# Second expert stage of a mixture-of-experts block: the order of the superblocks, and what each waits for

## The diff under test

An expert's 1024 slots are four quarters of 256. A superblock was the lower or the upper half; now it is the two outer quarters (even block) or the two middle ones (odd block). The second stage takes the outer blocks of experts 0 to 6 first, then their middle blocks, then both blocks of expert 7. Part 2 places and sends its second choices like parts 0 and 1 do, so that the first 48 dispatches are parts 0 to 2 complete; the 16 of part 3 are issued inside the expert stage, ahead of the scatters. The outer block of expert e waits for 48 dispatches if the counts say that the first three parts fill both outer quarters (at least 256 first choices, at least 256 second choices, and at most 768 first choices in all), and for 64 if not: `needs` writes the number to wait for, and SyncE loads it into a register. Output rows and the sums' ring now live in buffers of the attention stage that are free by then.

```diff
+ENDS = E - 1
+EDGE = CAP // 4
-ORDER = (..., tuple(range(NSB)))
+ORDER = (..., tuple(range(0, LATE, 2)) + tuple(range(1, LATE, 2)) + tuple(range(LATE, NSB)))
+EARLY_SENT = 6 * (NT // 4)
...
+            def needs(self, dve, ch):
+                totals = self.choice_totals()
+                dve.wait_ge(counts_done, 5)
+                ch.then(dve.tensor_scalar(need[:], totals[0:1, 0, :, 0], float(EDGE), 1.0, ALU.is_lt, ALU.mult))
+                ch.then(dve.scalar_tensor_tensor(need[:], totals[0:1, 1, :, 0], float(EDGE), need[:], ALU.is_lt, ALU.max))
+                ch.then(dve.scalar_tensor_tensor(need[:], totals[0:1, 0, :, 1], float(CAP - EDGE), need[:], ALU.is_gt, ALU.max))
+                dve.tensor_scalar(need_i[:], need[:], 16.0 * (K * NT - EARLY_SENT) / 4, 16.0 * EARLY_SENT / 4, ALU.mult, ALU.add).then_inc(needs_known, 1)
...
             def counts(self, pe, part):
...
                 if part == 3:
+                    last = nc.tensor.matmul(self.choice_totals(), ones_bf[:], self.before[:, part, :, :, 0::PT], start=True, stop=True)
                 last.then_inc(counts_done, 1)
...
             def place_steps(self, dve, ch, part):
...
-                tiles = lambda qs, k: self.place[:, k, PT * qs.start:PT * qs.stop].rearrange("p (q j) -> p q j", j=PT)
-                dve.tensor_tensor(tiles(own, 0), row[:, 0:1], outside[:, 0:1], ALU.add).then_inc(firsts_placed, 1)
-                if n:
-                    dve.tensor_tensor(tiles(late, 1), row[:, 1:1 + n], outside[:, 1:1 + n], ALU.add).then_inc(seconds_placed, 1)
+                dve.tensor_tensor(self.place[:, :, PT * part:PT * part + PT], row[:], outside[:], ALU.add).then_inc(placed, 1)
...
+            def dispatch_early(self, gp):
                 gp.wait_ge(last_marked, 1)
                 gp.wait_ge(xs_cleared, 16 * NSB)
                 gp.wait_ge(yt_cleared, 16 * 3 * NG)
-                for part in range(2):
-                    gp.wait_ge(seconds_placed, part + 1)
-                    send(2 * part, part, 1)
-                    gp.wait_ge(firsts_placed, part + 1)
-                    send(2 * part + 1, part, 0)
-                for part in range(2, 4):
-                    gp.wait_ge(firsts_placed, part + 1)
-                    send(2 + part, part, 0)
-                gp.wait_ge(seconds_placed, 3)
-                for part in range(2, 4):
-                    send(4 + part, part, 1)
+                for part in range(3):
+                    gp.wait_ge(placed, part + 1)
+                    self.send(gp, 2 * part, part, 1)
+                    self.send(gp, 2 * part + 1, part, 0)
+
+            def dispatch_late(self, gp):
+                gp.wait_ge(placed, 4)
+                self.send(gp, 6, 3, 0)
+                self.send(gp, 7, 3, 1)
...
-                self.y_sb = y_rows_out if f == 0 else new("y_sb", [P, YG, GT, C])
+                self.y_sb = y_rows_out if f == 0 else gather.yg[:].rearrange("p b k t c -> p (b k) t c")
                 if f == 1:
-                    self.ring = new("ring", [P, RING, GT, C])
+                    self.ring = route1.xns[:].rearrange("p g t c -> p (g t c)")[:, 0:RING * GT * C].rearrange("p (r t c) -> p r t c", r=RING, c=C)
...
             def sync_rows(self, sp):
-                for u in range(4):
-                    sp.wait_ge(sent_in[u], landings(K * NT - 4 + u))
+                def slot_rows(block):
+                    e, middle = divmod(block, 2)
+                    quarters = xs_dram[bass.ds(e * CAP, CAP), :].rearrange("(a p t) c -> p a t c", a=4, p=P)
+                    return quarters[:, 1:3] if middle else quarters[:, 0:4:3]
+
+                sp.wait_ge(needs_known, 1)
                 for s in range(NSB):
+                    if s < ENDS:
+                        e = self.order[s] // 2
+                        sent = sp.value_load(need_i[0:1, e:e + 1], min_val=16 * EARLY_SENT // 4, max_val=16 * K * NT // 4)
+                        for u in range(4):
+                            sp.wait_ge(sent_in[u], sent)
+                    elif s == ENDS:
+                        for u in range(4):
+                            sp.wait_ge(sent_in[u], landings(K * NT - 4 + u))
                     if s >= XG:
                         sp.wait_ge(y_ready, NSB + s - XG + 1)
                         sp.wait_ge(targets_known, s - XG + 1)
-                    sp.dma_start(self.xg[:, s % XG], token_rows(xs_dram, s * SEQ)).then_inc(slot_rows_in[s % XG], 16)
+                    sp.dma_start(self.xg[:, s % XG].rearrange("p (a t) c -> p a t c", a=2), slot_rows(self.order[s])).then_inc(slot_rows_in[s % XG], 16)
...
                 else:
-                    pe.wait_ge(sent_in[3], landings(K * NT - GT - 1))
+                    pe.wait_ge(sent_in[3], landings(EARLY_SENT - GT - 1))
                     for _ in range(WARM):
                         nc.tensor.transpose(bank[7][:, 0:P], ident[:], ident[:])
...
                     else:
+                        route1.dispatch_late(gp)
                         experts.scatter(gp)
```

More of the change, by code:

```diff
@@ L54 @@
 UPPER = 3
-ORDER = (tuple(range(NSB - 2 * UPPER)) + tuple(range(NSB - 2 * UPPER, NSB, 2)) + tuple(range(NSB - 2 * UPPER + 1, NSB, 2)), tuple(range(NSB)))
+ENDS = E - 1
+EDGE = CAP // 4
+ORDER = (tuple(range(NSB - 2 * UPPER)) + tuple(range(NSB - 2 * UPPER, NSB, 2)) + tuple(range(NSB - 2 * UPPER + 1, NSB, 2)),
+         tuple(range(0, LATE, 2)) + tuple(range(1, LATE, 2)) + tuple(range(LATE, NSB)))
+EARLY_SENT = 6 * (NT // 4)
 HEADS, HD = 16, 8
@@ L187, in macaron @@
         target = sb("target", [P, E * NCH], I32)
+        need = sb("need", [1, E])
+        need_i = sb("need_i", [1, E], I32)
         psum = ctx.enter_context(nc.psum_tensor("psum", [P, 8, 512], F32))
@@ L221, in macaron @@
         picked = sem("picked")
-        firsts_placed = sem("firsts_placed")
-        seconds_placed = sem("seconds_placed")
+        placed = sem("placed")
         row_marked = sem("row_marked")
@@ L226, in macaron @@
         sent_in = sems("sent_in", 4)
+        needs_known = sem("needs_known")
         counts_done = sem("counts_done")
@@ L363, in macaron, with __init__ @@
         class Route:
-            def __init__(self, f, front):
+            def __init__(self, f, front, rows_home=None):
                 self.f = f
+                kept = lambda name, shape, dt=F32: scoped(rows_home or front, f"{name}_{f}", shape, dt)
+                if f == 1:
+                    self.place = kept("place", [P, K, NT], I32)
+                self.xb = XB if f == 0 else NG
+                self.xns = kept("xns", [P, self.xb, GT, C if f == 0 else XW])
                 new = lambda name, shape, dt=F32: scoped(front, f"{name}_{f}", shape, dt)
@@ L375, in __init__ @@
                     self.choice = new("choice", [P, K * NT, E], BF16)
-                self.xb = XB if f == 0 else NG
-                self.xns = new("xns", [P, self.xb, GT, C if f == 0 else XW])
                 self.xT = new("xT", [P, 2, SEQ])
@@ L382, in __init__ @@
                     self.before = new("before", [P, 4, K, E, 1 + PT], BF16)
[L383 to L387, removed]
+                    self.prod = new("prod", [P, 3, PT, E])
+                    self.rank = new("rank", [P, 3, PT])
+                    self.first_row = new("first_row", [P, K, PT])
+                    self.row = new("row", [P, K, PT])
+                    self.outside = new("outside", [P, K, PT])
                     self.share = new("share", [P, E, PT])
-                    self.place = new("place", [P, K, NT], I32)
             def open(self, stage):
@@ L699, in tiles_of, with count_bank, choice_totals @@
                 return slice(GT * PARTS[self.f][part], GT * PARTS[self.f][part + 1])
+            def count_bank(self):
+                return psum[:, 4:6].rearrange("p b (t c) -> p (b t) c", t=2)[:, 0:3, C + HEADS:C + HEADS + PT * E].rearrange("p g (e j) -> p g e j", j=PT)
             @staticmethod
[L702 to L712, removed]
+            def choice_totals():
+                return psum[:, 5, 256 + C + HEADS:256 + C + HEADS + 2 * K * E].rearrange("p (k e u) -> p k e u", e=E, u=2)
@@ L714, in counts @@
             def counts(self, pe, part):
                 pe.wait_ge(picked, part + 1)
[L721 to L728, removed]
@@ L729, in counts @@
-                last = nc.tensor.matmul(firsts, ones_bf[:], above(own, 0), start=False, stop=True)
-                if n:
[L731 to L736, removed]
+                to = self.count_bank()
@@ new lines, in counts @@
+                bits = lambda k: self.pick[:, part, k, :, 1:]
+                above = lambda k: self.before[:, part, k, :, 0:PT]
+                firsts, full, seconds = to[:, 0], to[:, 1], to[:, 2]
+                nc.tensor.matmul(firsts, tri[:], bits(0), start=True, stop=False)
+                nc.tensor.matmul(firsts, ones_bf[:], above(0), start=False, stop=True)
+                nc.tensor.matmul(seconds, tri[:], bits(1), start=True, stop=False)
```

(52 more changed lines are left out.)

## The program it belongs to

```python
x = x + 0.5 * ffn(layernorm(x))        # 8 x 512 tokens of 128 features
x = x + linear_attention(layernorm(x))
x = x + 0.5 * ffn(layernorm(x))        # the change acts here

def ffn(x, wg, w1, b1, w2, b2):        # E = 8 experts, K = 2 choices
    N = 4096
    capacity = K * N // E              # 1024 slots for each expert
    xt = x.reshape(N, 128)
    scores = softmax(xt @ wg)
    topv, topi = top_k(scores, K)
    topv = topv / sum(topv)
    # all first choices are counted before all second choices
    flat = one_hot(topi.T, E).reshape(K * N, E)
    pos = sum((cumsum(flat, axis=0) - 1) * flat, axis=-1)
    valid = pos < capacity             # later rows are dropped
    disp = zeros(E, capacity, 128).at[topi, pos].add(xt)
    h = relu(disp @ w1 + b1)           # hidden size 512
    y = h @ w2 + b2
    return sum(topv * valid * y[topi, pos])
```

## The kernel as it stood

| what | value |
|---|---|
| median of 3 runs | 490.11 us (490.04 to 492.04) |
| the profiled execution's own time | 486.39 us |
| its span | 484.6 us |
| mean granted TensorE clock | 0.859 of full |
| busy share of the span: PE | 71% |
| DVE | 73% |
| ACT | 49% |
| POOL | 56% |
| dispatches, 64 | 62.1 us busy, 970 ns each, from 256.6 to 341.7 us |
| scatters of the second stage, 64 | 69.5 us busy, 1,085 ns each |

### Its profile

One profiled execution on the slowest core, in us unless ns is written; L12 is line 12 of the kernel. 1 busy time (PEld: TensorE's weight loads), 2 busy tenths in 40 slices (PEclk: granted clock), 3 DMA queues, 4 the chain that ended last, 5 costly groups with the idle time before them and its releaser, 6 DMA issues. The chain is left out here.

```text
span 484.6 us, 6027 instructions
## 1 busy us (share of the span) xinstructions
PE 345.1 (71%) x1710; PEld 282.4 (58%) x1710; DVE 353.3 (73%) x1084; ACT 236.6 (49%) x431; POOL 271.2 (56%) x302
## 2 busy tenths in 40 slices
PE   7923589999999636788878864000889999999400
PEld 6902268888888424576767753000768888888300
DVE  6799289988888545788889887200178999999584
ACT  3588156766766323454464642200166666776200
POOL 8000777666661566666567666777205766666720
PEclk9999999999999956777778795555799999999855
DMA  8930315666664521111111111111502332211499
GB/s 245 353 119 1 104 50 168 204 203 223 222 216 151 160 58 43 43 44 44 40 45 55 49 56 50 55 61 55 169 3 78 92 93 82 81 63 39 136 335 292
DMA packets 45216, 55.48 MB, mean 114 GB/s; under 512 B 6694, under 2 KB 28736, under 8 KB 45184
## 3 DMA queue, kind: packets, MB, share of 16 engines
q1 hardware_dynamic: 32304, 35.40, 22.2%
q0 software_dynamic: 8512, 17.60, 12.9%
q10 hardware_dynamic: 4368, 2.10, 1.5%
HBM read 25.98 MB, written 29.10 MB: 114 GB/s over the span
## 5 line engine op out<-in xcount | busy, mean ns | idle before, releaser
L1104 ACT ACTIVATE hf<-psum,bcol 128x512 f32<-128x512 f32 x128 | 88.5, 691 | 65.4 <-PE psum L1041 62.3
L1010 POOL DMA_INDIRECT xg<-xn_dram,gidx x64 | 66.9, 1045 | 67.4 <-POOLq L1671 38.0
L996 POOL DMA_INDIRECT yt_dram<-y_sb,target x64 | 69.5, 1085 | 52.5 <-DVE y_sb L1157 33.9
L1141 DVE TENSOR_TENSOR hl<-hf,hh 128x512 fp32r<-128x512 f32 x128 | 88.1, 698 | 5.9 <-ACT hh L1106 3.1
L1250 POOL DMA_INDIRECT yg<-y_dram,slot x64 | 61.7, 964 | 47.6 <-DMA yg<-y_dram,slot 30.3
L838 POOL DMA_INDIRECT xs_dram<-xns,place x64 | 62.1, 970 | 24.3 <-DMA xs_dram<-xns,place 14.4
L1130 DVE TENSOR_TENSOR xl<-psum,xh 128x512 fp32r<-128x512 f32 x32 | 21.9, 684 | 50.8 <-ACT xh L1089 50.8
L1037 PE MATMUL psum<-xh,wres 128*128 128x512 f32 x128 | 53.7, 420 | 3.9 <-ACT xh L1089 3.9
L1052 PE MATMUL psum<-hh,wres 128*128 128x512 f32 x128 | 52.5, 410 | 0.0
L1041 PE MATMUL psum<-xl,wres 128*128 128x512 f32 x128 | 51.3, 401 | 0.8 <-DVE xl L1130 0.7
L1038 PE MATMUL psum<-xh,wres 128*128 128x512 f32 x128 | 51.1, 399 | 0.0
(11 more groups left out here) (239 smaller groups left out, 747.6 us busy)
## 6 DMA issues: line engine op xcount, KB each, us to landing
yt_dram<-zeros SPq DMA_DIRECT2D x24, 256.0 KB, 3.5
ring<-yt_dram SPq DMA_DIRECT2D x24, 256.0 KB, 5.3
xs_dram<-zeros SPq DMA_DIRECT2D x16, 288.0 KB, 2.8
xg<-xs_dram SPq DMA_DIRECT2D x16, 288.0 KB, 2.8
wexp_raw<-in_L_ffn_w SPq DMA_DIRECT2D x16, 256.0 KB, 6.3
y_dram<-y_rows_out SPq DMA_DIRECT2D x16, 256.0 KB, 2.4
x_sb<-in_L_attn_x SPq DMA_DIRECT2D x8, 256.0 KB, 3.7
xn_dram<-xns SPq DMA_DIRECT2D x8, 256.0 KB, 6.3
```

The lines of the kernel that those rows point to most:

```text
L996: gp.indirect_dma_start(out=yt_dram, out_offset=bass.IndirectOffsetOnAxis(ap=target[:, j:j + 1], axis=0), in_=self.y_sb[:, s % YG, t], in_ ...
L1010: gp.indirect_dma_start(out=self.xg[:, s % 4, t], out_offset=None, in_=xn_dram, in_offset=bass.IndirectOffsetOnAxis(ap=gidx[:, j:j + 1], a ...
L1104: one = nc.scalar.activation(self.hf[:, c], bank[1 + c][:], ACT.Relu, bias=bcol[:, at:at + 1])
L1141: dve.tensor_tensor(self.hl[:, s % 2, c], self.hf[:, c], self.hh[:, s % 2, c].bitcast(F32), ALU.subtract).then_inc(hl_ready[c], 1)
```

## A guess before measuring

The prediction took GpSimd's dispatches to bound the kernel where the change acts, the other engines waiting. It summed 490.1 - 20.3 (16 dispatches off the wait) + 1 (added work) = 470.8 us, range 467 to 477.

## On the chip

Change in run time: -4.3%.

The changed kernel takes 470.78 us in the median of ten runs (466.73 to 477.28). The kernel before, run beside it on the same chip, takes 490.89 us. The ratio is 0.9568 (95% interval 0.9532 to 0.9604); it leaves out slow runs, those more than 1.5% above the fastest of their kernel, and the profiled execution after the change is one of these.

The account below looks back on a forecast made before the run.

Parts of the forecast that it names:

- The 20.3 us for 16 dispatches: GpSimd after the 48th dispatch: the last 16 cost 20.35 us with nothing else running; 20.3 us comes off the time.
- The chain behind the last dispatch moves with it: Expert stage start: warm-up and first real transposes hang on landings and move with the last dispatch, to about 327.6 us.
- About 1 us for what is added: Slot loads in quarters, register loads on the queue engine and a later first transpose may cost 1 us together.
- Dispatches and scatters beside the first superblocks: Late 16 dispatches, 1.3 to 1.6 us each, end at 342 to 348 us; first scatter waits up to 5 us.
- The end moves with the start: Expert stage: its end moves with its start, the last expert still being last; TensorE limits at 6.37 us per superblock.
- Experts that need all 64: Expert 0 lacks first choices in three parts, its load waits for all 64: about 492 us; slower, chance 0.04.
- The first 48 dispatches keep their pace: GpSimd queue: dispatches 1 to 48 keep their places, so their pace should stay, the 48th issued at 321.38 us.

## Review

### Why the time came out as predicted

The main cause is one wait. In the kernel before the first superblock waited for 64 dispatches while every other engine stood still; the last 16 took GpSimd 20.35 us. The change lets it start after 48. With everything of the change kept and only that wait put back to 64 (and with it the wait of TensorE's warm-up), the kernel took 489.35 us against 489.46 for the kernel before (ratio 0.9986, 0.9948 to 1.0023), against 470.78 us with it. A wait for 56 gave 479.66 us, half way. That the forecast of 470.8 us met the median of 470.78 to the last digit is luck: the interval of the ratio alone is 3.5 us wide, and several of the parts below came out otherwise than they were told.

**The 20.3 us for 16 dispatches: right.** The prediction took 16 intervals of 1.27 us off the time before. Profiles give 26.54 - 6.61 = 19.93 us, and in a second pair 26.44 - 6.66 = 19.78 us, for the stretch from the 48th dispatch to TensorE's first real transposes. The timed ratio gives 0.0432 x 490.89 = 21.2 us, with 19.4 to 23.0 from its interval.

**The chain behind the last dispatch moves with it: right in time, not in what it hangs on.** The forecast had the warm-up (50 transposes whose results nobody reads) and the first real transposes hang on landings and keep their distance. From the last dispatch waited for to the first real transposes it was 347.92 - 341.73 = 6.19 us and is 334.61 - 328.00 = 6.61 us. But the warm-up did not wait for a landing. TensorE's rows, first of the changed kernel, then of the one with the wait for 64 put back:

```profile
326.75 7.85 PE L1085 MATMUL psum<-ident 128*128 128x128 f32 x50 [16.27 <-PEq L1824]
```

```profile
342.25 7.45 PE L1085 MATMUL psum<-ident 128*128 128x128 f32 x50 [35.30 <-DMA xs_dram<-xns,place]
350.29 0.66 PE L1038 MATMUL psum<-ident,xg 128*128 128x128 f32 x4 [0.60 <-DMA xg<-xs_dram]
```

L1824 is the line of the program block that holds the attention stage. With the change the warm-up starts when GpSimd passes the end of that block, as it issues its 47th dispatch (326.73 us), 3.85 us after the 44th, on which the code has it wait; before the change it starts with the 63rd (340.47 and 340.46 us), as long after the 60th. In the kernel with the wait put back the end of the block is passed long before, the warm-up starts 2.32 us after its dispatch, and the first real transposes come 5.27 us after the 64th, as soon as the slot rows are in. In the changed kernel the slot rows, 2.9 us from their load at 330.64 us, are in about 1 us before the transposes, which start when the warm-up ends. An earlier or shorter warm-up might win up to that 1 us; no run here tried it.

**About 1 us for what is added: not shown.** The forecast added 1 us for slot loads in quarters, register loads and a later first transpose. The first transpose does come 0.42 us later behind its dispatch, and 0.63 us in the second pair of profiles (6.66 against 6.03), but that is the warm-up, 7.85 us long against 7.45 and 7.91 against 7.30: TensorE's clock rose later in it, with 0.96 granted from 344 to 346 us before and 0.68 from 330 to 332 us after. The kernel before with nothing changed but that its last 16 dispatches are left out has nothing of what is added, and its warm-up is 8.14 us. The slot loads by quarters land after 2.9 us in the median, 2.8 before. The counts cost four VectorE operations, whose rows in its timeline are

```profile
310.52 0.15 DVE L725 TENSOR_SCALAR need<-psum 1x8 f32<-1x8 f32 x1
310.71 0.15 DVE L726 SCALAR_TENSOR_TENSOR need<-psum,need 1x8 f32<-1x8 f32 x1
310.90 0.15 DVE L727 SCALAR_TENSOR_TENSOR need<-psum,need 1x8 f32<-1x8 f32 x1
311.09 0.16 DVE L728 TENSOR_SCALAR need_i<-need 1x8 int32<-1x8 f32 x1
```

They are done 17 us before the 48th dispatch goes out. In timed runs everything that is added came to 0.7 us of gain, with 2.5 us of gain and 1.1 us of loss as bounds, when the wait alone was put back; 1 us of cost lies within that, and so does none.

**Dispatches and scatters beside the first superblocks: hidden, as said, with one size off.** The late 16 took 22.74 us, 1.42 us each, within the 1.3 to 1.6 us that were given. Leaving the 16 out gave 471.9 us, no gain. The forecast had the first scatter's rows ready at 343 us and the scatter held back by up to 5 us. The rows are ready some 18 us after the first transposes (353.11 - 334.61 = 18.50, before 366.19 - 347.92 = 18.27), which on the forecast's own 327.6 is 346 and not 343. So the dispatches were out before they were wanted, and the hold-up did not occur.

**The end moves with the start: right.** From the first transposes to the end it is 137.6 us after and 136.7 us before, 136.6 and 136.8 in the second pair.

**Experts that need all 64: did not matter.** The way to a slower kernel was that expert 0 has too few choices in the first three parts. SyncE's waits in the changed kernel (line, what it waited for, us, times, longest) say otherwise; L962 is the wait for the number that the counts gave, L965 the later one for all 64:

```profile
SPq L962 <- DMA xs_dram<-xns,place: 3.0, 2, 2.8
...
SPq L965 <- DMA xs_dram<-xns,place: 0.2, 1, 0.2
```

Its longest is 2.8 us, a short wait for the 48th, not one for the 64th, 22.7 us later; where that wait was put back, the same line stands at 23.1 us with a longest of 21.9. SyncE issues six loads from 330.64 to 336.75 us, all before the 64th dispatch at 350.74, so experts 0 to 5 all had their fill after 48. Other inputs may give an expert fewer choices, and then its wait returns; no run here tried that.

**The first 48 dispatches keep their pace: not borne out by the profiles.** The forecast had the first real transposes at 327.6 us; they came at 334.61 and 333.52 us in the two profiles of the changed kernel. The 48th dispatch started at 328.00 and 326.86 us, where the forecast had 321.38, its place in the first profile of before. Part is the run (324.34 us in a second profile of before). The rest lies between the 1st and the 32nd dispatch, 46.4 to 48.3 us in five profiles of the new code against 43.4 to 45.1 in three of the old; from there to the 48th all eight take 21.4 to 21.6 us. Its cause stays open, and the timed runs, with the wait put back, leave room for some 2 us of loss at most. The later start is why the first two profiles differ by 12.4 us: 19.9 us won at the wait, less 1.6 before the first dispatch, 5.0 between it and the 48th, and 0.9 after the first transposes. The last is not in the second pair, 136.6 against 136.8 us.

### What to carry to other kernels

Where a stage waits for a queue of equal transfers and every other engine is idle, price the wait in transfers: count the ones that the first piece of work needs, and each one taken out of the wait is worth its full issue interval (1.27 us here), as long as nothing else sets the start. Look in the trace for what is second in line there: here it was a warm-up that began at the end of a program block and ended about 1 us after the data were in. Choose the tiles of the next stage by what arrives first: slots filled from both ends make the outer quarters ready early, and a count made on the chip is there to guard the inputs for which that fails (no run here had such inputs). Test it by putting back the wait alone, and with a value half way. A single pair of profiles can't do that: here it missed 7.7 of the 20.1 us that the medians show.

### What the runs showed of the hardware

A dispatch's issue interval grows from 1.27 to 1.42 us when DVE, ACT, PE and the slot loads run beside it: 22.74 us for 16 against 20.35. Of these 2.4 us 1.0 is a single idle gap, of 1.30 us in place of 0.30, around the first slot load (1.22 us at the same place in the second profile), and 0.5 one dispatch that took 1.49 us in place of 0.97.

The landing of a dispatch takes 2.3 us in the median in all eight profiles, though it moves only 128 x 576 B = 73,728 B; the longest took 3.8 to 4.4 us. The Trainium skill, DMA: Bandwidth & Descriptors, section "Anatomy of one DMA — SWDGE (gpsimd) path", fits a DMA that GpSimd issues as about 2.0 us plus its bytes at 436e3 B/us; an estimate from that page is 2.0 + 0.17 = 2.2 us, and the median agrees to 0.1 us.

TensorE's granted clock was 0.50 (1.2 GHz) while it stood idle from 315 to 320 us, and 1.00 (2.4 GHz) from 335 us, behind 50 warm-up transposes. Those ran 7.85 us and ended where the first real transposes began. So they did in the kernel before (7.45 us), where the slot rows, 2.8 us from their load at 344.60 us, were in about 0.5 us earlier.
